# Expert-row shift laid into DRAM first, rows added by accumulating transfers; tail of the loop worked by batch

## The edit

1. `hrows` is written beforehand by one transfer with the shift (sb) in its first half and gb in its second. The four additions of the shift to H2 (three on GpSimd, L461, one on VectorE, L911) go; GpSimd then issues four accumulating transfers that add H2 onto `hrows`.
2. `rows3` and the weights of `column_means` and `bias_rows` are 96 rows deep instead of 3; the rows beyond are zeros (one more memset on GpSimd, and SyncE waits for it before it loads b2, br and W2).
3. TensorE's order between router and loop: `places` stands ahead of all remaining `be1_w2`; one half of the column means stands ahead of `slot_table`, and two `be1_w2` and the bias rows behind it. ScalarE copies, and VectorE subtracts, in halves that follow; both gate diagonals are made by ScalarE behind the loop. Expert table operations of VectorE stand ahead of its wait for the slot table.
4. Behind the loop, Y is loaded, summed and stored batch by batch (eight transfers of 256 KB in, eight of 128 KB out; before, four of 512 KB in and two of 256 KB with four of 128 KB out). TensorE sums batches 2, 3, 6, 7 and VectorE with ScalarE 0, 1, 4, 5; the residual enters in one matmul per batch instead of four per group.

```diff
+DVE_B, PE_B, PEB = (0, 1, 4, 5), (2, 3, 6, 7), (1, 7, 4, 5)
-        to_mean, to_bias = pl[0:3, L_CB:L_CB + P], pl[0:3, L_CB + P:L_CB + 2 * P]
+        to_mean, to_bias = pl[:, L_CB:L_CB + P], pl[:, L_CB + P:L_CB + 2 * P]
-        rows3 = sb("rows3", [3, E * D])
+        rows3 = sb("rows3", [96, E * D])
...
# SyncE
+            sp.wait_ge(zero_ok, 1)
             sp.dma_start(rows3[2:3, :], b2.rearrange("(a e) d -> a (e d)", a=1)).then_inc(s_b2, 16)
...
-            sp.dma_start(hrows.rearrange("(b s) d -> b s d", b=B)[:, :, D:2 * D],
-                         modrows[:, 3:4, :].broadcast_to([B, S, D])).then_inc(s_pre, 16)
+            sp.dma_start(hrows.rearrange("(b s) d -> b s d", b=B),
+                         modrows[:, 2:4, :].rearrange("b (a k) d -> b a (k d)", a=1).broadcast_to([B, S, 2 * D])).then_inc(s_pre, 16)
...
-            for g in (0, 1, 2, 3):
-                if g == HDVE:
-                    sp.wait_ge(h2_dve, 1)
-                else:
-                    sp.wait_ge(h2_pool, g + 1 if g < HDVE else g)
-                sp.dma_start(hrows[g * TG * P:(g + 1) * TG * P, 0:D].rearrange("(t p) d -> p t d", p=P),
-                             H2[:, g * TG:(g + 1) * TG, :]).then_inc(s_h, 16)
...
+            for b in (b for pair in zip(DVE_B, PE_B) for b in pair):
+                sp.dma_start(Y[:, b * C:(b + 1) * C, :, :].rearrange("p t k d -> p t (k d)"),
+                             results[b * S * TOP:(b + 1) * S * TOP, :].rearrange("(t p k) d -> p t (k d)", p=P, k=TOP)).then_inc(s_y[b], 16)
+            for n in range(len(DVE_B)):
+                for b, done in ((DVE_B[n], f_out), (PE_B[n], f_copy)):
+                    sp.wait_ge(done, n + 1)
+                    sp.dma_start(out_v[:, b * C:(b + 1) * C, :], xn[:, b * C:(b + 1) * C, :]).then_inc(s_out, 16)
...
# GpSimd
+            gp.memset(rows3[:, :], 0.0).then_inc(zero_ok, 1)
...
-            gp.wait_ge(s_modr[3], 16)
+            gp.wait_ge(s_pre, 16)
             for g in range(G):
-                if g != HDVE:
-                    gp.wait_ge(h2_ok, g + 1)
-                    gp.tensor_tensor(*with_shift(g), ALU.add).then_inc(h2_pool, 1)
+                gp.wait_ge(h2_ok, g + 1)
+                gp.dma_start(hrows[g * TG * P:(g + 1) * TG * P, 0:D].rearrange("(t p) d -> p t d", p=P),
+                             H2[:, g * TG:(g + 1) * TG, :], accum_op=ALU.add).then_inc(s_h, 16)
...
# VectorE
-            v.tensor_tensor(h2v, h2v, MB[:, HDVE * BG:(HDVE + 1) * BG, 3:4, :].broadcast_to([P, BG, C, D]), ALU.add).then_inc(h2_dve, 1)
...
-            ve.wait_ge(w2_scaled, E)
-            ve.wait_ge(cs_mm, 2)
-            for e in W2_ORDER:
+            for n, e in enumerate(W2_ORDER):
+                ve.wait_ge(w2_scaled, n + 1)
+                ve.wait_ge(cs_mm, 1 if e >= E // 2 else 2)
...
# TensorE
+            places()
             be1_w2(6)
-            places()
-            for e in W2_ORDER[3:]:
-                be1_w2(e)
+            be1_w2(7)
+            be1_w2(0)
+            be1_w2(1)
+            column_means(1)
             slot_table()
-            column_means()
-            bias_rows()
+            be1_w2(2)
+            be1_w2(3)
+            bias_rows(1)
+            column_means(0)
+            bias_rows(0)
...
+            def gated(n):
+                b = PE_B[n]
+                pe.wait_ge(f_diag, n // BG + 1)
+                pe.wait_ge(s_y[b], 16)
+                for k in (1, 0):
+                    for i in range(C):
+                        t = b * C + i
+                        ins = mm(ps[:, PEB[n], i * D:(i + 1) * D], gdiag[n // BG][:, t % TG, k, :], Y[:, t, k, :],
+                                 start=False, stop=k == 0, skip_group_check=True)
...
+            keep_clock(8, YB[(NS - 1) % 3])
+            for n in range(len(PE_B)):
+                gated(n).then_inc(f_mm, 1)
```

More of the change, by code:

```diff
@@ L183, in build @@
         rowt = sb("rowt", [96, 3, 2, D])
-        MB = sb("MB", [P, B, 4, D])
+        MB = sb("MB", [P, B, 3, D])
         st = sb("st", [P, NT, 6])
@@ L258, in build @@
         s_pl, s_b2, s_w2, s_g2 = sem("s_pl"), sem("s_b2"), sem("s_w2"), sem("s_g2")
-        s_modw, s_modr = sem("s_modw"), [sem(f"s_modr{n}") for n in range(4)]
+        s_modw, s_modr = sem("s_modw"), [sem(f"s_modr{n}") for n in range(3)]
         s_h = sem("s_h")
         dve, pool = sem("dve"), sem("pool")
-        ready = sem("ready")
+        ready, zero_ok = sem("ready"), sem("zero_ok")
         silu_ex, silu = sem("silu_ex"), sem("silu")
@@ L288, in build @@
         s_res = [sem(f"s_res{u}") for u in range(U)]
-        s_y, need_ok = [sem(f"s_y{g}") for g in range(G)], sem("need_ok")
+        s_y, need_ok = [sem(f"s_y{b}") for b in range(B)], sem("need_ok")
         f_gate, f_sum, f_out, s_out = sem("f_gate"), sem("f_sum"), sem("f_out"), sem("s_out")
         f_diag, f_mm, f_copy = sem("f_diag"), sem("f_mm"), sem("f_copy")
-        be2_ok, h2_pool, h2_dve, dm_ok, gt_mm, gt_cp, sh_mm, sh_ok = (sem(n) for n in ("be2_ok", "h2_pool", "h2_dve", "dm_ok", "gt_mm", "gt_cp", "sh_mm", "sh_ok"))
+        be2_ok, dm_ok, gt_mm, gt_cp, sh_mm, sh_ok = (sem(n) for n in ("be2_ok", "dm_ok", "gt_mm", "gt_cp", "sh_mm", "sh_ok"))
         class Steps:
@@ L345, in _ @@
             sp.wait_ge(s_modw, 16)
[L346 removed]
+            for n, k in enumerate((0, 1, 3)):
                 sp.dma_start(MB[:, :, n, :], modrows[:, k, :].rearrange("(a b) d -> a b d", a=1).broadcast_to([P, B, D])).then_inc(s_modr[n], 16)
[L348 to L349 removed]
+            sp.dma_start(hrows.rearrange("(b s) d -> b s d", b=B),
+                         modrows[:, 2:4, :].rearrange("b (a k) d -> b a (k d)", a=1).broadcast_to([B, S, 2 * D])).then_inc(s_pre, 16)
             sp.dma_start(be2t[:, :], be2).then_inc(s_b2, 16)
@@ L373, in _ @@
                 sp.wait_ge(s_res[u], sent[u])
[L374 to L385, removed]
+            for b in (b for pair in zip(DVE_B, PE_B) for b in pair):
[5 more added lines that the diff above has]
+                    sp.dma_start(out_v[:, b * C:(b + 1) * C, :], xn[:, b * C:(b + 1) * C, :]).then_inc(s_out, 16)
             for u in range(U):
                 sp.wait_ge(s_res[u], 16 * len(range(u, NS, U)))
-            sp.wait_ge(s_out, 16 * (len(BY_PE) + BG * len(BY_DVE)))
+            sp.wait_ge(s_out, 16 * B)
         @block.gpsimd
@@ L585, in _ @@
             scale_w2(3)
-            scale_w2(4)
             be_rows(1)
-            scale_w2(5)
+            for n in range(4, E):
+                scale_w2(n)
+            a(warm[:, 3:4], eps[:, :], ACT.Sqrt)
             be_rows(0)
-            scale_w2(6)
-            scale_w2(7)
-            a(warm[:, 3:4], eps[:, :], ACT.Sqrt)
             def gate_diagonals(n):
@@ L600, in gate_diagonals, with cb_copied @@
                 last.then_inc(f_diag, 1)
[L602 to L607, removed]
+            def cb_copied(n):
+                h = 1 - n
+                ac.wait_ge(cb_mm, n + 1)
                 nc.scalar.copy(cbb[:, h * E // 2:(h + 1) * E // 2, :].rearrange("p e d -> p (e d)"), ps[:, 4 + h, :]).then_inc(cb_ok, 1)
+            cb_copied(0)
             def turn_rows(t):
@@ L648, in _ @@
             turn_rows(0)
+            cb_copied(1)
+            relu_rows(0)
             for t in range(NS + 2):
@@ L651, in _ @@
                     turn_rows(t + 1)
-                if t < NS:
+                if 1 <= t < NS:
                     relu_rows(t)
@@ L663, in _, with gate_rows @@
                     roots(t - 1)
-            def gate_rows(g):
-                ac.wait_ge(s_y[g], 16)
-                for t in range(g * TG, (g + 1) * TG):
+            def gate_rows(b):
+                ac.wait_ge(s_y[b], 16)
+                for t in range(b * C, (b + 1) * C):
                     a(Y[:, t, 1, :], Y[:, t, 1, :], ACT.Copy, scale=gate[:, 1, t:t + 1]).then_inc(f_gate, 1)
             def sums_out(n):
-                g = BY_PE[n]
+                b = PE_B[n]
                 ac.wait_ge(f_mm, n + 1)
-                nc.scalar.copy(xn[:, g * TG:(g + 1) * TG, :].rearrange("p t d -> p (t d)"), ps[:, SHB[g], :]).then_inc(f_copy, 1)
+                nc.scalar.copy(xn[:, b * C:(b + 1) * C, :].rearrange("p t d -> p (t d)"),
+                               ps[:, PEB[n], 0:C * D]).then_inc(f_copy, 1)
+            ac.wait_ge(gates_ok, 1)
+            gate_diagonals(0)
             gate_diagonals(1)
[L677 to L680, removed]
+            for n in range(len(DVE_B)):
+                gate_rows(DVE_B[n])
+                sums_out(n)
         @block.vector
@@ L932, in _ @@
                                 ALU.is_equal).then_inc(onerow_ok, 1)
+            me.then(v.scalar_tensor_tensor(nt[:, 1, :], nti[:, :], float(P), nt[:, 0, :], ALU.mult, ALU.add))
+            me.mark(v.tensor_tensor(cmps[:, :, :], siota[0:1, :].rearrange("p (s a) -> p s a", a=1).broadcast_to([1, NS, E - 1]),
+                                    nt[0:1, 1:2, 0:E - 1].broadcast_to([1, NS, E - 1]), ALU.is_ge))
             ve.wait_ge(tab_mm, 1)
```

(36 more changed lines are left out.)

8 lines of the change are left out of this document (removed).

## What the kernel has to compute

```python
mod = (_silu(L0_c) @ L0_wmod).reshape(8, 6, 1, -1)          # sa, ca, ga, sb, cb, gb
h = _layernorm(x) * (1 + ca) + sa
x = x + ga * attention(h)      # corr by FFT, all values sorted, softmax, applied to V, @ Wo + bo
h = _layernorm(x) * (1 + cb) + sb
logits = h @ Wr + br;  p = softmax(logits);  probs, idx = top_k(p, 2);  probs /= probs.sum()
hh = _layernorm(relu(h @ W1[e] + b1[e]), g1[e], be1[e])      # F = 512
y  = _layernorm(relu(hh @ W2[e] + b2[e]), g2[e], be2[e])     # D = 128
x = x + gb * sum_k probs[k] * y[idx[k]]
```

## The kernel as it stood

| what | value |
|---|---|
| median of 3 runs | 184.3 us (183.42 to 186.5) |
| profiled execution | 184.17 us, span 182.4 us |
| TensorE busy | 168.4 us (92%) |
| VectorE, ScalarE, GpSimd busy | 149.0, 129.0, 103.1 us |
| chain that ended last, by engine | PE 75%, DMA 9%, DVE 8% |
| mean granted TensorE clock | 0.953 |
| loop, start of one tile to the next (L1277 at 90.62 and 92.91 us) | 2.29 us |
| L1223, slot table, 32 matmuls from 62.89 us | 2.52 us |
| L1145, be1 @ W2 of five experts, 40 matmuls from 57.00 us | 4.53 us |
| first matmul of the loop (L1272) / third tile's first (L1277) | 72.5 us / 79.17 us |
| ScalarE L599, eight gate diagonals | 2.43 us |

### Its profile

How to read it: one execution, slowest core, us unless ns; L and a number is a source line. 1 busy time by engine, 2 the same in 40 slices (tenths; PEclk the granted TensorE clock), 3 DMA queues, 4 the chain that set the end, 5 groups by cost and what they waited for, 6 DMA issues and landing times.

```text
span 182.4 us, 4681 instructions
## 1 busy us (share of the span) xinstructions
PE 168.4 (92%) x1247; PEld 148.2 (81%) x1247; DVE 149.0 (82%) x603; ACT 129.0 (71%) x381; POOL 103.1 (57%) x115
## 2 busy tenths in 40 slices
PE   0799999989999799999999999999999999998962
PEld 0367888779997562899999999999999999995562
DVE  0789998969699948479999999999999999998470
ACT  3426556496769792478888888888888888883651
POOL 5028004659344047777777777777777777754300
PEclk9999999999969955599999999999999999999999
DMA  5899169560005109577667666676756675311787
GB/s 182 292 287 349 34 192 275 176 168 8 2 16 166 51 13 293 176 205 207 204 189 191 190 193 211 166 197 195 197 186 198 191 189 172 107 45 32 235 283 201
DMA packets 25715, 31.29 MB, mean 172 GB/s; under 512 B 2529, under 2 KB 17281, under 8 KB 25690
## 3 DMA queue, kind: packets, MB, share of 16 engines
q1 hardware_dynamic: 22570, 23.33, 43.6%
q0 software_dynamic: 3120, 7.67, 14.1%
HBM read 26.32 MB, written 5.72 MB: 176 GB/s over the span
## 4 chain that ended last, share of the span: by engine, by line
PE 75%; DMA 9%; DVE 8%; issue 2%; SPq 2%; ACT 1%; POOL 1%; DVEq 1%; POOLq 0%
PE ps L1283 20%; PE ps L1292 18%; PE ps L1277 5%; DMA X<-x 4%; PE ps L1106 4%; PE ps L1272 4%; DMA w2r<-results 4%; PE ps L1198 3%; PE ps L1177 2%; PE ps L1298 2%; PE ps L1129 2%; PE ps L1153 2%; PE ps L1092 2%; PE ps L1158 2%; PE ps L1192 2%
## 5 line engine op out<-in xcount | busy, mean ns | idle before, releaser
L464 POOL DMA_INDIRECT wide<-hrows,token x39 | 38.5, 987 | 19.6 <-issue 10.4
L467 POOL DMA_INDIRECT results<-AD,into x39 | 39.1, 1002 | 15.4 <-issue 8.8
L1283 PEld LDWEIGHTS ps<-QK,w1s 128*128 128x128 f32 x312 | 41.8, 198 | 2.2 <-ACT QK L612 1.1
L1283 PE MATMUL ps<-QK,w1s 128*128 128x128 f32 x312 | 43.0, 282 | 0.0
L1292 PE MATMUL ps<-w2x,QK 128*128 x312 | 41.3, 275 | 0.0
L1292 PEld LDWEIGHTS ps<-w2x,QK 128*128 128x128 f32 x312 | 38.0, 191 | 0.0
L618 ACT ACTIVATE QK<-ps 128x512 f32<-128x512 f32 x39 | 23.3, 598 | 9.8 <-PE ps L1283 9.8
L632 ACT ACTIVATE QK<-QK 128x512 f32<-128x512 f32 x39 | 24.6, 630 | 0.0
L986 DVE TENSOR_TENSOR QK<-QK 128x256 f32<-128x256 f32 x39 | 16.4, 419 | 2.4 <-ACT QK L632 2.4
L971 DVE BATCH_NORM_STATS2 yst<-TTx 128x6 f32<-128x128 f32 x39 | 11.5, 294 | 4.9 <-ACT TTx L622 0.5
L1277 PE MATMUL ps<-oneb,b1x 96*128 x39 | 15.4, 394 | 0.0
(11 more groups left out here) (209 smaller groups left out, 333.3 us busy)
## 6 DMA issues: line engine op xcount, KB each, us to landing
w1s<-W SPq DMA_DIRECT2D x39, 256.0 KB
MB<-modrows SPq DMA_DIRECT2D x4, 512.0 KB, 7.9
w2r<-results SPq DMA_DIRECT2D x4, 512.0 KB, 5.4
X<-x SPq DMA_DIRECT2D x4, 256.0 KB, 7.3
hrows<-modrows SPq DMA_DIRECT2D x1, 1024.0 KB
hrows<-H SPq DMA_DIRECT2D x4, 256.0 KB, 2.3
cst<-const SPq DMA_DIRECT2D x1, 971.0 KB, 6.7
wide<-hrows,token POOLq DMA_INDIRECT x39, 3.3
```

What stands on the lines that cost most here:

```text
L464: gp.indirect_dma_start(XG[:, t % UX, :], None, hrows, bass.IndirectOffsetOnAxis(token[:, t:t + 1], 0)).then_inc(s_xg[t % UX], 16)
L467: gp.indirect_dma_start(results, bass.IndirectOffsetOnAxis(into[:, t:t + 1], 0), yo[:, t % U, :], None).then_inc(s_res[t % U], 16)
L1283: ins = mm(ps[:, t % 2, c * P:(c + 1) * P], w1s[:, t % WS, c * P:(c + 1) * P], xT[:, t % 2, :], start=False, stop=c == FC - 1, skip_group_ ...
```

## A guess before measuring

The loop was to stay at 2.29 us a tile, 39 times, with only the ways in and out moving: 184.3 - 2.2 - 2.4 - 1.3 = 178.4, stated as 178.6 us, range 175.8 to 182.6 us.

## On the chip

Faster: a run takes 0.83% less time than it did.

| | before | changed |
|---|---|---|
| median of 20 runs each | 184.86 us (183.42 to 187.37) | 183.79 us (181.91 to 187.68) |
| ratio to before | | 0.9917, 95% interval 0.9888 to 0.9945 |
| profiled execution, its span | 184.17 us, 182.4 us | 183.71 us, 181.9 us |
| mean granted clock of TensorE | 0.953 | 0.991 |

The change is 0.8% faster. 178.6 us had been forecast; the time lies outside the range. The comparison leaves disturbed runs out, so a ratio need not be that of the two medians.

The account below looks back on a forecast made before the run.

Parts of the forecast that it names:

- an earlier start of the loop: Between router and loop: with 96 rows deep operands and less thin work, the loop begins about 2.2 us sooner.
- its first two tiles at a faster clock: At the loop's entry: the first two tiles, 6.7 us at mostly half clock before, take some 2.4 us less.
- a shorter last sum: Behind the loop: 16 matmuls in 2.04 us become 8 in about 1.0, with smaller copy and store; 1.3 us gained.
- 1.6 us off the time at which the table is ready: Slot table: VectorE's 1.33 and 0.87 us operations shrink without GpSimd's additions, and places skip be1 @ W2; 1.6 us sooner.
- all at full clock: TensorE behind the slot table: two be1 @ W2 and three quarters of the mean and bias rows take 4.6 us.
- TensorE, not the gather, opened the loop: Behind the table: column means and bias rows, 3.77 and 3.62 us at clock 0.50, opened the loop before.
- The loop keeps its 2.29 us a tile: In the loop: 2.29 us a tile, 39 times, untouched by the change.
- Loading 2 MB took 6.55 us: Behind the loop: loading 2 MB took 6.55 us before and still does.
- The forecast's way to no gain: Half clock to the third tile, accumulating transfers taking VectorE's or gathers' time, gate diagonals (4.9 us) holding the tail: about 185 us.
- the forecast's 8 us: Ahead of the loop: the accumulating transfers have about 8 us of slack before the first gather.

## Review

### Why the prediction was wrong

The sum was 184.3 us, less 2.2 for an earlier start of the loop, 2.4 for its first two tiles at a faster clock, and 1.3 for a shorter last sum: 178.4 us. Measured were 183.79 us (median) against 184.86, a ratio of 0.9917 (0.9888 to 0.9945), which is 1.5 us. The direction was right, the size was not. From the first product of the attention's output to the end, the profile of before has 143.3 us and that of after 141.5: 1.8 us of a forecast 5.9. Ahead of that product the profile of after is 1.4 us longer, since an early input landed later (10.8 us against 9.4); it lands between 9.1 and 11.0 us in the profiles of all variants (at 10.4 with the batchwise end alone, which leaves the start as it was), and is chance.

**The main cause of the outcome.** The gain is the earlier way into the loop: the third tile begins 3.0 us sooner, counted from the first product of the attention's output. By the ratios, whose intervals just touch, the accumulating shift and the rest of the front give it only together: the whole change has 0.9917, the change with the shift made by additions again 0.9976 (0.9931 to 1.0021), the shift alone 0.9984 (0.9934 to 1.0034). It fell short of the forecast in three places, by 1.6, 0.8 and 1.7 us in the two profiles: TensorE waits for gathers at the loop's entry, the loop does not carry all of the early entry to its end, and the batchwise end gains nothing. That the end gains nothing is shown in the time as well (the batchwise end alone on the kernel before: 1.0009, 0.9970 to 1.0049); the other two are read from profiles.

- **The table: right in size, in part for another reason.** "1.6 us off the time at which the table is ready" held. The tokens, with which the gathers can start, came 1.9 us sooner behind the attention's output (24.7 us against 26.6). VectorE's operation of 1.33 us took 0.29 and the one of 0.87 took 0.40. But the first of them was not what the table hung on before: the mask behind it was ready at 55.5 us, and TensorE, with the expert rows and one expert's be1 @ W2 ahead of the places (each token's place among its expert's tokens), came to them at 55.9. With the batchwise end alone on the kernel before, that operation took 0.29 us by chance, and the tokens came no sooner (26.7 us). The rest was gained where the places no longer stand behind be1 @ W2, and by the clock: the 32 products of the expert rows took 5.4 us before and 3.8 in the changed kernel's profile. In three other profiles of the new front they took 5.3 to 5.5 us, and there the tokens came after 25.0 to 25.2 us, so about 0.4 of the 1.9 us is that chance. The kernels with additions have 26.6 to 27.0 us, the others 24.7 to 25.2 but one of 26.5, whose expert rows took 6.4 us. The Trainium skill, GPSIMD Engine Reference, Key points, says that GpSimd shares its SBUF interfaces with VectorE and contends with VectorE's instructions that have two SBUF inputs; the trace agrees for the 1.33 us operation, which reads two and ran beside an addition on GpSimd.
- **The clock: came back further than forecast.** That 96 rows and less thin work would bring it back held: behind the slot table TensorE worked at full clock from 65 to 70 us, and what stood there took 4.5 us, the forecast's case of "all at full clock" (4.6). So TensorE was ready for the loop 4.5 us sooner behind the attention's output, not 2.2. With the rows 3 deep again the clock stood at 0.50 from 63 to 75 us while TensorE was busy all the time, the third tile coming 16.0 us after the tokens instead of 12.5. In all four profiles with 3 rows the last of these products ran at half clock; in all seven with 96 rows it ran at full clock.
- **The entry: wrong, 3.0 us instead of 4.6.** The step that failed is the term of 2.4 us for the first two tiles: from TensorE's readiness to the third tile they took 8.3 us instead of 6.8, 1.5 us longer and not 2.4 shorter. "TensorE, not the gather, opened the loop" was read from before and carried over. Once TensorE was ready at 69.3 us instead of 72.5, the third gather, 5.0 us from issue to landing, held it 1.6 us, beside four W1 loads that filled the DMA engines (share 0.94 from 70 to 73 us); it stood half idle and its clock fell, so that the second tile's first product took 1.92 us instead of about 1.1. With the third W1 load held back the third tile came 10.8 us after the tokens instead of 12.5, its two tiles took 5.0 us, and the median was 0.4 us lower, less than executions of one kernel differ. With the old end in place, the same hold took the third gather from 5.2 to 2.9 us. So the two terms of the entry could not be added: the sooner TensorE is ready, the longer it waits for gathers that are counted from the tokens. The Trainium skill, DMA: Bandwidth & Descriptors, Issuing engines are not separate DMA queues, says that transfers issued by different engines run on the same 16 DMA engines and interleave; the trace agrees, as the gathers issued by GpSimd beside SyncE's four loads took up to 5.0 us, and later ones of the same kernel 2.7.
- **Given back: not in the sum, 0.8 us.** "The loop keeps its 2.29 us a tile" was right for most tiles, and was taken to carry every early microsecond to the end. 3.0 us at the third tile were 2.7 at the issue of the scatter that the loads of `results` wait for, and 2.2 at the first of these loads. Of the last 0.5 us, 0.1 is the scatter's landing (2.35 us against 2.24) and 0.4 the time from there to SyncE's first load (0.63 us against 0.27). The 0.3 ahead of the scatter is not explained; single tiles of 2.36 us stand in this loop, and up to 2.6 in others.
- **A floor behind that.** GpSimd issues 78 gathers and scatters one by one, about 1.0 us each and 0.3 us between, from the first tokens on. In four kernels whose third tile began 10.5 to 11.1 us after the tokens, the scatter that the loads of `results` wait for came 98.4 to 98.5 us after them, in each; with only the first 16 tiles gathered it came at 98.0 and no longer stood behind GpSimd's own issue. The kernel before had it at 100.4, so, as an estimate from these two figures, only 2.0 us of an entry sooner behind the tokens could reach the end, where the forecast had 3.0 (4.6 less the 1.6 of the table). In the changed kernel's profile, at 99.6, this floor was not yet reached. It is not all that takes an early entry back: with the shift alone and with the shift by additions the scatter came at 99.2 and 100.0 after third tiles at 11.3 and 11.5, and waited for VectorE and not for GpSimd.
- **The end: wrong, 0.4 us longer instead of 1.3 shorter.** "The last sum falls from 16 matmuls in 2.04 us to 8 in about 1.0" came true (1.13 us) and gained nothing, since the sum was priced alone. "Loading 2 MB took 6.55 us" was the fourth transfer's own time; from the first issue to the last landing it took 8.2 us, and 8.6 in eight pieces. ScalarE's work on one batch stood behind its copy of another, so that VectorE's last sum ended 10.6 us behind the first load's issue instead of 9.5. Eight stores instead of six pass through SyncE: the fifth waited for VectorE until 178.0 us, and it and the three behind it took 2.0 us to issue, until 1.7 us after the last sum. The batchwise end alone on the kernel before measured 1.0009 (0.9970 to 1.0049), which leaves no room for a gain of 1.3 us; that the end got longer is within what chance does to it.
- **The other side.** The forecast's way to no gain named the half clock, the accumulating transfers and ScalarE's gate diagonals. The accumulating transfers had less room than the forecast's 8 us: their traffic ended 2.3 us before the first gather was issued. The diagonals did hold ScalarE's first weighting until 172.1 us, but the last sum and the stores, not they, set the end.

What stays open: what the 1.6 us at the entry are worth in the median, since neither holding the W1 load nor turning the third tile's rows later moved the time clear of noise. That the shift alone gains nothing in the median while its profile has the third tile 4.1 us sooner goes with the clock: that execution had a mean granted clock of 0.981, the other nine 0.944 to 0.972, and the kernel before has 0.944 to 0.972 in 29 executions. Executions of one kernel differ by up to 5 us here, those with the lower clock being mostly the longer ones, and where TensorE's clock falls differs between profiles of the same front.

### What to carry to other kernels

When the engine that opened a stage is made faster, price the next to be ready, transfers with their landing times under the load that the earlier start brings, and not only the engine's own work. An engine that issues gathers and scatters one by one sets a floor counted from its first issue, though it is never on the chain of before. Look in the trace of before how long that engine goes without a pause. Behind the last sum price the issue of stores on their queue as well: smaller pieces shorten the last sum and lengthen the queue. And before a slowed operation is priced, see whether it is on the chain.

### What the runs showed of the hardware

- With operands 3 rows deep TensorE's clock fell, or stayed down, while it was busy without a pause. With the shift alone it went from 1.00 (63 to 66 us) to 0.50 from 67 us on; with the rows 3 deep again it stood at 0.50 for 12 us and more, 5.4 us of which are these products. The same products 96 rows deep, with zeros in the rest, ended at 1.00 in all seven profiles. The zeros cost one memset of 0.95 us on GpSimd.
- The clock of one and the same stretch differs between executions: the 32 products of the expert rows took 3.82 us in the changed kernel's profile, 5.45 us with the old end put back, and 6.40 us with the W1 load held.
- Four accumulating transfers of 256 KB landed in 5.9 us each (median, 4.7 to 6.9), where the plain ones took 2.3. They held nothing up: their traffic ended at 63.3 us, and the first gather was issued at 65.6.
- GpSimd issued a gather or a scatter of 128 rows in about 1.0 us, with 0.3 us to the next, in every profile.
- A gather of 128 KB landed in 5.0 us beside four loads of 256 KB (DMA share 0.94) and in 2.7 us in the same kernel when it was issued six microseconds later, at 74.6 us (share 0.56 from 73 to 77 us).
